# Earlier count of the loaded x, earlier first ranks, a later sum of columns and two queues for the first pages in a GNN and mixture-of-experts kernel

## The diff under test

SyncE counts the parts of x as they land, before it issues the loads of the gate, the expert weights and the biases. The one-off reduction of picked_cols to pair_values moves on VectorE from ahead of the second layer to behind it, and GpSimd's split of the summed second biases no longer waits for it. TensorE ranks the first pair of groups (places(0)) between residual(2) and residual(3), and prepare(1), residual(4) and residual(5) stand behind the small matmul of the biases. SyncE issues the even ones of the first seven pages, behind the first three blocks of weights, and ScalarE the odd ones. VectorE copies xt(0) ahead of the norm of page 2.

```diff
             for i in range(2, LOADS):
                 load_x(i)
+            for i in range(LOADS):
+                sp.wait_ge(x_load[i], 16)
+                sp.sem_inc(x_loaded, G // LOADS)
+
             sp.dma_start(wg_raw[:], wg).then_inc(fw_loaded, 16)
...
-            for i in range(LOADS):
-                sp.wait_ge(x_load[i], 16)
-                sp.sem_inc(x_loaded, G // LOADS)
-
...
+            def load_first_page(b):
+                r = b % ROWS_RING
+                _, values = nc.values_load_multi_w_load_instructions(
+                    block_table[b:b + 1, 0:1], engines=[SP_ENGINE], min_val=0, max_val=ROWS - PAGE,
+                    skip_runtime_bounds_check_because="the table is made from counts of tokens")
+                sp.dma_start(page[:, r], rows_dram[bass.ds(values[0], PAGE), :]
+                             ).then_inc(page_loaded[r], 16)
...
             for b in range(W_RING - 1):
                 load_weights(b)
+            sp.wait_ge(first_rows_written, 16)
+            for u in range(2):
+                sp.wait_ge(row_sent[u], TILES // 2 * 16)
+                sp.wait_ge(pad_sent[u], C2 // 2 * 16)
+            for b in range(0, PAGES_AHEAD, 2):
+                load_first_page(b)
             for b in range(W_RING - 1, NB):
                 load_weights(b)
...
-            pool.wait_ge(pair_const, 2)
+            pool.wait_ge(pair_const, 1)
...
-            for b in range(PAGES_AHEAD):
+            for b in range(1, PAGES_AHEAD, 2):
                 load_page(b)
...
             dve.memset(counts[:, 0, :], 0.0).then_inc(counts_zeroed, 1)
-            dve.wait_ge(dispatch_const, DISPATCH_CONSTS)
-            dve.tensor_reduce(pair_values[:, 1:3], picked_cols[:], AX_X, ALU.add).then_inc(pair_const, 1)
-
...
+            dve.wait_ge(dispatch_const, DISPATCH_CONSTS)
+            dve.tensor_reduce(pair_values[:, 1:3], picked_cols[:], AX_X, ALU.add).then_inc(pair_const, 1)
             for g in range(2):
                 x2_stats(g)
                 x2_means(g)
...
             norm_page(0)
             norm_page(1)
-            norm_page(2)
             dve.wait_ge(bias_ready, 1)
             keep_xt(0)
+            norm_page(2)
             keep_xt(1)
...
             residual(2)
+            places(0)
             residual(3)
             pe.wait_ge(fb2_step, 5)
             pe.wait_ge(y_ready, G)
             for h in range(3):
                 ins = pe.matmul(fb2_ps, stack_one(h), fb2_parts[:, h, :], start=(h == 0), stop=(h == 2))
             ins.then_inc(fb2_done, 1)
-            for i in range(PAIRS):
+            prepare(1)
+            residual(4)
+            residual(5)
+            for i in range(1, PAIRS):
```

## What the kernel has to compute

```python
def gnn(features, A, W1, b1, g1, be1, W2, b2, g2, be2):
    A_norm = A + eye(n)
    deg = sum(A_norm, axis=0) + sum(A_norm, axis=1) - diagonal(A_norm)
    dinv = rsqrt(deg)
    A_hat = A_norm * dinv[:, None] * dinv[None, :]
    x = einsum('nm,bmd->bnd', A_hat, features).reshape(-1, d)
    h = relu(batchnorm(x @ W1.T + b1, g1, be1))
    return batchnorm(h @ W2.T + b2, g2, be2).reshape(b, n, -1)

def ffn(x, Wg, bg, W1, b1, W2, b2):
    _, idx = top_k(x @ Wg + bg, 2)
    mask = one_hot(idx, 8).sum(axis=-2)
    h = gelu(einsum('td,edh->teh', xf, W1) + b1[None], approximate=False)
    y = einsum('teh,ehd->ted', h, W2) + b2[None]
    return einsum('ted,te->td', y, mask)

x = x + gnn(layernorm(x), adj, ...)
x = x + ffn(layernorm(x), ...)
```

## Where the time went without the edit

| | before |
|---|---|
| time, median of 3 runs | 463.85 us (457.38 to 465.7) |
| time of the profiled execution | 453.45 us |
| its span | 451.7 us |
| mean granted clock of TensorE | 0.883 |
| PE busy | 359.9 us (80%) |
| DVE busy | 219.8 us (49%) |
| ACT busy | 201.1 us (45%) |
| POOL busy | 207.4 us (46%) |
| DMA traffic | 47.97 MB |

### One profiled run, no edit

One profiled execution on the slowest core, in us unless ns is written; L12 is line 12 of the kernel. 1 busy time (PEld: TensorE's weight loads), 2 busy tenths in 40 slices (PEclk: granted clock), 3 DMA queues, 4 the chain that ended last, 5 costly groups with the idle time before them and its releaser, 6 DMA issues.

```text
span 451.7 us, 9356 instructions
## 1 busy us (share of the span) xinstructions
PE 359.9 (80%) x2437; PEld 307.6 (68%) x2437; DVE 219.8 (49%) x843; ACT 201.1 (45%) x536; POOL 207.4 (46%) x292
## 2 busy tenths in 40 slices
PE   5419999879889689786120499999999999999990
PEld 3318888424367567554020399999999999999990
DVE  6247986558746555566630234344444434433330
ACT  3404675668544323332100155555555556555560
POOL 5515884440102566666670034545445454445551
PEclk9859999999988966787555599999999999999997
DMA  8900000000000111111134556665666666666520
GB/s 280 325 7 1 0 1 1 7 0 0 0 1 13 43 42 48 51 42 43 43 103 121 166 172 186 192 201 189 198 195 189 194 186 186 185 192 197 176 71 0
DMA packets 56926, 47.97 MB, mean 106 GB/s; under 512 B 8312, under 2 KB 54654, under 8 KB 56882
## 3 DMA queue, kind: packets, MB, share of 16 engines
q1 hardware_dynamic: 36386, 31.54, 21.8%
q10 hardware_dynamic: 15536, 7.37, 6.6%
q0 software_dynamic: 4960, 8.54, 5.7%
HBM read 13.06 MB, written 12.25 MB: 56 GB/s over the span
## 4 chain that ended last, share of the span: by engine, by line
PE 51%; issue 34%; SPq 8%; DVE 2%; DMA 1%; ACTq 0%; POOL 0%; ACT 0%; POOLq 0%; DVEq 0%
PE psum L1311 19%; PE psum L1294 18%; PE psum L1137 6%; PE psum L1285 2%; SPq L412 2%; PE psum L1147 1%; PE psum L1148 1%; PE psum L1146 1%; SPq L378 1%; PE psum L1307 1%; SPq L395 1%; SPq L409 1%; SPq L399 1%; DMA page<-rows_dram 1%; DVE h_stats L827 1%
## 5 line engine op out<-in xcount | busy, mean ns | idle before, releaser
L753 ACT ACTIVATE hid<-psum,fb_block 128x128 f32<-128x128 f32 x364 | 103.7, 368 | 88.5 <-PE psum L1294 85.4
L606 POOL DMA_INDIRECT out_dram<-out_page,page x91 | 89.4, 983 | 115.9 <-DVE out_page L1078 60.0
L1311 PE MATMUL psum<-fw_all,hid 128*128 x728 | 101.2, 282 | 0.0
L1294 PE MATMUL psum<-xt,w_ring 128*128 128x128 f32 x728 | 98.0, 278 | 1.2 <-DVE xt L1072 1.2
L1294 PEld LDWEIGHTS psum<-xt,w_ring 128*128 128x128 f32 x728 | 90.3, 195 | 1.5 <-DVE xt L1072 1.5
L1311 PEld LDWEIGHTS psum<-fw_all,hid 128*128 128x128 f32 x728 | 89.2, 193 | 1.1
L600 POOL DMA_INDIRECT rows_dram<-h_space,slot x64 | 61.8, 966 | 53.4 <-DVE slot L1009 36.0
L1078 DVE TENSOR_TENSOR out_page<-psum,page 128x128 f32<-128x128 f32 x91 | 26.5, 292 | 74.4 <-PE psum L1311 52.4
L1137 PE MATMUL psum<-a_t,phase_buf 128*128 128x256 f32 x128 | 32.0, 396 | 16.1 <-DVE xt_lo L844 16.1
L1072 DVE COPY xt<-psum 128x128 f32<-128x128 f32 x91 | 26.4, 290 | 37.3 <-PE psum L1285 31.8
L1285 PE MATMUL psum<-ident,xn 128*128 128x128 f32 x91 | 25.5, 280 | 21.7 <-DVE xn L1065 21.7
(11 more groups left out here) (183 smaller groups left out, 480.7 us busy)
## 6 DMA issues: line engine op xcount, KB each, us to landing
w_ring<-fw_all SPq DMA_DIRECT2D x182, 128.0 KB
page<-rows_dram ACTq DMA_DIRECT2D x91, 66.0 KB
x_sb<-in_x_dram SPq DMA_DIRECT2D x8, 512.0 KB, 6.5
out_dram<-out_page,page POOLq DMA_INDIRECT x91
fw_all<-in_L_ffn_W_dram SPq DMA_DIRECT2D x1, 1024.0 KB, 8.4
fw_all<-in_L_ffn_W_dram SPq DMA_DIRECT2D x2, 512.0 KB, 9.3
rows_dram<-h_space,slot POOLq DMA_INDIRECT x64
rows_dram<-pad_rows SPq DMA_DIRECT2D x15, 66.0 KB, 1.7
```

Of the source, the lines that this page charges most:

```text
L606: pool.indirect_dma_start(out=out_rows, out_offset=bass.IndirectOffsetOnAxis(ap=page_tokens[:, b % ROWS_RING, TOKEN:TOKEN + 1], axis=0), i ...
L753: act.activation(hid[:, b % 2, c, :], hid_ps[:, b % 2, k, f, :], ACT.Gelu, bias=fb1_block[:, c, b:b + 1]).then_inc(gelu_done, 1)
L1294: ins = pe.matmul(hid_ps[:, b % 2, k, f, :], w_ring[:, w, k, f * P:(f + 1) * P], xt[:, b % NORM_RING], start=True, stop=True)
L1311: ins = pe.matmul(o, hid[:, b % 2, c, :], down_weight(experts[k], f), start=False, stop=(c == 2 * FT - 1))
```

## A guess before measuring

The prediction saw three stretches each waiting for one engine, with row writes pacing dispatch and TensorE the expert stage; -14.5, -3.4, -3.1 and +3.2 sum to -17.8 us, from 463.85 to about 446 us, 437 to 455 in 8 of 10.

## Timing with the edit

Faster: a run takes 4.9% less time than it did.

| | before | after |
|---|---|---|
| time, median of 10 runs | 465.72 us (457.38 to 467.97) | 439.09 us (435.69 to 440.7) |
| ratio | | 0.9511, 95% interval 0.9444 to 0.9578 |
| time of the profiled execution | 453.45 us | 438.19 us |
| its span | 451.7 us | 436.4 us |
| mean granted clock of TensorE | 0.883 | 0.904 |

By the ratio the change saves 22.8 us (0.0489 x 465.72), with an interval of 19.7 to 25.9. The medians alone differ by 26.6 us, as the ratio leaves out slow runs, those more than 1.5% above the fastest of their kernel, and these are seven of the ten of before.

What follows compares the result with a forecast made beforehand.

Steps and rivals of the forecast that it cites:

- The count of x moved ahead: At the start: VectorE's 14.53 us wait for SyncE's count of x all but vanishes, with nothing hiding the loss: -14.5 us.
- The reduction of the picked columns moved behind the second layer: Second layer: VectorE's reduction before its first group no longer holds TensorE for 3.36 us: -3.4 us.
- The ranks of the first pair of groups made earlier: Dispatch stage: row writes start near 139.8 us instead of 142.96, and the 64 writes pace the stage: -3.1 us.
- The first pages on SyncE: First pages: page 0 issues later behind three weight blocks, the earlier xt(0) copy wins back about 1.6 us: +3.2 us.
- The way to the other side: Expert stage: SyncE starts the fourth weight block late, TensorE starves at half clock, 20 us more, ending at 466 us.

## Review

### Why the prediction was right on the time and wrong in two terms

The main cause of the measured gain is the count of x at the start. Before, SyncE raised the semaphore x_loaded only after it had issued 33 other loads (30 small ones and three of the 2 MB of expert weights, which the prediction counted as small too); VectorE stood 14.53 us for it, and TensorE 16.14. With only this count moved, in the kernel before, the first layer's statistics came 15.9 us sooner (68.44 us against 84.31) and the kernel took 447.92 us, 17.6 us less by its ratio of 0.9619 (12 to 23) and 14.4 us less by the medians. The whole change measured 439.09 us against 465.72, ratio 0.9511, or 22.8 us less. The forecast of 446 us with 437 to 455 held the time, but its sum of 17.8 us lies under the interval of the gain, 19.7 to 25.9 us. That the time still fell into the range is in part luck: one term promised 3.1 us that did not come, another was 4.9 us too small, and the errors have opposite signs.

- **The count of x moved ahead, forecast -14.5 us: right, and 1.4 us short.** The wait vanished, and in the timed runs nothing later gave it back. What the forecast left out was the clock. Ahead of its idle 16 us TensorE had run; after them, from 32 to 36 us, the kernel before was granted 0.54 of full speed, mostly the 1.2 GHz level, and 8 matmuls of the aggregation took 3.59 us. In the kernel after, with 1.71 us of idle time, the clock was 1.00 from 16 to 24 us, and the same 8 took 1.99 us.

```profile
32.00:36.00 4.00, 3.65 (x9) 2.99 (x10) 3.83 (x23) 0.00 (x0) 1.64 (x1) 0.54 0.00 0
```

```profile
16.00:20.00 4.00, 2.29 (x12) 1.88 (x11) 3.72 (x20) 1.54 (x4) 3.64 (x5) 1.00 0.20 52
```

  The first row is the kernel before, the second the kernel after; the clock is the third figure from the end. The Trainium skill, TensorE: Matmul & The Clock Gate, Part 1, states that the array's clock is gated by how busy TensorE has been of late. The traces agree: 0.54 after 16.14 us of waiting, 1.00 after 1.71 us.

- **The reduction of the picked columns moved behind the second layer, forecast -3.4 us: the mechanism was right, the size wrong.** With the reduction put back ahead of the second layer the kernel took 447.61 us, 8.3 us more than with it behind. The forecast took only TensorE's wait, 3.36 us. In the trace of that kernel the wait (3.37 us) was followed by a stretch at 0.59 of the full clock (78 to 82 us), and the second layer ended 5.1 us later. The two traced executions of the kernel before kept the full clock behind the same wait (1.00 from 94 to 98 us); their second layer took 36.9 us against 33.3 in the kernel after, 3.6 us and no more. The other 3 us come later and no run shows their cause. This term is most of what the sum lacked.

- **The ranks of the first pair of groups made earlier, forecast -3.1 us: wrong.** With the ranks put back behind prepare(1) the kernel took 438.74 us, ratio 0.9514 against 0.9511: no difference. The step that failed is that the 64 row writes pace this stage to its end, so that an earlier first batch of eight shifts all that follow. The first batch did start early: 118.46 us against 125.00 with late ranks, in part because the granted clock was 1.00 there from 110 to 115 us and 0.59 with late ranks. But the second came at 136.18 against 137.63, and GpSimd stood 7.62 us between. In two other traces with early ranks (all pages on ScalarE, and the reduction ahead of the second layer) the first batch began at 121.77 and 124.73 us, and the second followed 18.2 and 18.9 us later, against 12.6 us with late ranks: what the first batch gained, the step behind it lost. While GpSimd issues row writes, what TensorE has finished reaches the other engines late. In the kernel after this now hit before the second pair of groups was ranked: TensorE's order has the preparation of the third pair ahead of those ranks, and ScalarE's copy for it waited 4.85 us, until 129.23 us. TensorE had ended the matmul it waits for at 125.50 us, and the early batch of writes ended at 128.56.

```profile
127.60 0.96 POOL L614 DMA_INDIRECT rows_dram<-h_space,slot  x1 [0.30 <-issue]
...
129.23 0.59 ACT L711 COPY h_space<-psum 128x512 f32<-128x512 f32 x1 [4.85 <-remote]
...
129.87 0.66 PE L1113 MATMUL psum<-ident,h_space 128*128 128x128 f32 x4 [3.92 <-issue]
```

  That the writes cause it was shown by holding them back until all slots were made: VectorE's waits of this kind fell from 21.3 us to none and a step from 12.5 us to 8.6. So the writes do pace the stage, but by eight writes plus a tail in which the next pair is held up. Whether it is the descriptors, the transfers or the signals that collide is open. The Trainium skill, DMA: Bandwidth & Descriptors, section SWDGE vs HWDGE vs iDMA, says that software on GpSimd computes the descriptor bytes for DMAs issued there. The trace has GpSimd busy 0.96 us per write, and shows nothing of how the signals are held.

- **The first pages on SyncE, forecast +3.2 us: right in kind in the traces, 1.1 us too dear.** Page 0 was issued behind three blocks of weights. The stretch from the last row write to the first up matmul grew from 18.8 to 20.9 us, +2.1. With all pages back on ScalarE it was 17.9 us, so the queue costs 3.1 us, and 0.9 us are left for what the earlier copy of xt(0) gives back, where the forecast had about 4.9 and 1.6. In the times the kernel with all pages on ScalarE was 1.2 us faster (438.42 us, ratio 0.9484 against 0.9511), which the intervals don't part from nothing.

- **The way to the other side, that SyncE falls behind with the weights and TensorE starves at half clock, did not happen.** SyncE kept the weight ring filled: TensorE waited 0.5 us for the turned pages in the whole expert stage of the kernel after, and the granted clock was 0.99 from 239 to 425 us.

The single parts fit the whole: 17.6 us for the count, 8.3 for the reduction, 0 for the ranks and 1.2 lost by the pages make 24.7 us, inside 19.7 to 25.9. The fit is loose, as the count alone is known only to 12 to 23 us. A closer one: the kernel before with the count alone took 447.92 us, the kernel after without the move of the reduction 447.61 us, so the count and the reduction are all of the gain that the times show.

What stays open is why the kernel before needs 457 to 468 us in its timed runs, at a clock of 0.869 to 0.878 where it is on record, and 453.5 and 454.5 us in its two profiled ones at 0.883 and 0.882. A second layer that drops to half clock after its wait, as in the two experiments that keep the wait (38.4 and 38.5 us instead of 36.9), would explain 1.5 us of it. A dispatch stage like the one traced with the count alone (124.2 us instead of 115.8, from the same code) would explain 8.4. No trace of the kernel before shows either.

### What to carry to other kernels

Put a semaphore that others wait for directly behind what it counts, not behind whatever else the queue has to issue: one late count here was worth more than all other moves. Here a wait of TensorE cost its length plus the half-clock stretch that followed in some executions, and a single profile can miss the second part; time the change before sizing it. Making one step of a pipeline earlier gains nothing unless the next step can follow, so ask what the second step waits for before counting the shift.

### What the runs showed of the hardware

While GpSimd's indirect row writes are under way, other engines can see the completion of a TensorE matmul over 4 us late: 4.4 us in the kernel before (150.08 to 154.45 us) and 4.7 with late ranks (131.80 to 136.54), although another batch let it through at once (225.49 to 225.53). With no writes under way the delay was 0.03 to 0.04 us in each of the last seven steps.

The same wait of TensorE ahead of the second layer, 3.4 us long in four traces, left the granted clock at 1.00 in two executions (94 to 98 us) and was followed by 0.59 and 0.63 in two others (78 to 82 us).
